# Gathering an embedding by position on 100 partitions, with the first norm on rows, instead of by sequence on 128 with transposes and column stores

**Trace summary.** The page is one execution under the profiler, slowest core; times in us unless marked ns, Lnnn a source line. Parts: engine busy times, 40 slices in busy tenths (PEclk is TensorE's granted clock), DMA queues, the critical chain, the costliest instruction groups (busy, mean ns, idle before and its releaser), DMA issues. The chain is left out here.

```text
span 1753.6 us, 29344 instructions
## 1 busy us (share of the span) xinstructions
PE 1464.1 (83%) x9713; PEld 762.1 (43%) x9713; DVE 975.0 (56%) x2925; ACT 822.1 (47%) x1347; POOL 318.9 (18%) x322
## 2 busy tenths in 40 slices
PE   3435443879997979996899887999899899999998
PEld 1211111853334934442465554666466533333332
DVE  3231111148885178885677764999455555555554
ACT  1132222137673147775788873666433333333332
POOL 7777750000000000002000003333255100000000
PEclk9655555989998989997899996999899879999999
DMA  4899998210000200002000000111000000000000
GB/s 69 44 56 64 54 47 29 67 51 1 1 2 15 85 5 2 1 1 76 1 2 2 2 2 21 49 48 48 28 0 0 0 7 19 19 25 19 19 19 31
DMA packets 61345, 45.21 MB, mean 26 GB/s; under 512 B 10042, under 2 KB 54211, under 8 KB 61112
## 3 DMA queue, kind: packets, MB, share of 16 engines
q1 hardware_dynamic: 54840, 37.25, 15.1%
q0 software_dynamic: 6400, 6.57, 5.9%
HBM read 21.96 MB, written 6.81 MB: 16 GB/s over the span
## 5 line engine op out<-in xcount | busy, mean ns | idle before, releaser
L493 POOL DMA_INDIRECT e_rows<-in_item_emb_dram,e_ids x200 | 188.9, 944 | 63.2 <-issue 60.0
L812 ACT ACTIVATE f_g<-f_pf,gelu_b 128x400 f32<-128x400 f32 x256 | 139.1, 601 | 17.2 <-PE f_pf L756 15.2
L1657 DVE TENSOR_SCALAR x_hm<-x_pf,x_b 128x512 f32<-128x512 f32 x100 | 75.1, 751 | 120.5 <-PE x_pf L1560 120.5
L674 PE MATMUL c_po<-region,toep 100*100 (+3 forms) x1024 | 120.5, 279 | 24.9 <-PEq L449 14.1
L1616 ACT ACTIVATE x_hm<-x_pf,x_b 128x512 f32<-128x512 f32 x100 | 68.7, 687 | 132.8 <-PE x_pf L1560 132.8
L674 PEld LDWEIGHTS c_po<-region,toep 100*100 100x100 f32 (+1 forms) x1024 | 116.9, 175 | 28.5 <-issue 28.3
L756 PE MATMUL f_pf<-f_z,d1c 64*64 64x400 f32 x1024 | 117.7, 532 | 0.0
L1560 PE MATMUL x_pf<-x_xn,x_w1c 64*128 64x512 f32 x400 | 114.8, 651 | 0.0
L858 DVE BATCH_NORM_STATS2 f_stats<-conv_out 100x6 f32<-100x64 f32 x512 | 108.6, 220 | 0.0
L1567 PE MATMUL x_po<-x_hm,x_w 128*64 128x512 f32 x400 | 107.6, 620 | 0.0
L970 POOL TENSOR_TENSOR a_wbase<-a_wbase,ident 128x128 f32<-128x128 f32 x2 | 1.2, 622 | 570.7 <-DMA a_wbase<-in_r_base_dram 570.7
(11 more groups left out here) (257 smaller groups left out, 3119.0 us busy)
## 6 DMA issues: line engine op xcount, KB each, us to landing
toep<-lag_kernels SPq DMA_DIRECT2D x32, 314.1 KB
region<-e_x SPq DMA_DIRECT2D x100, 64.0 KB
out_dram<-x_outs SPq DMA_DIRECT2D x25, 256.0 KB, 2.0
r_wa<-expert_w SPq DMA_DIRECT2D x64, 64.5 KB, 1.8
r_wb<-expert_w SPq DMA_DIRECT2D x64, 64.5 KB, 1.8
e_rows<-in_item_emb_dram,e_ids POOLq DMA_INDIRECT x200
expert_w<-in_r_w_dram SPq DMA_DIRECT2D x1, 2193.0 KB, 8.1
e_dft<-in_dft_dram SPq DMA_DIRECT2D x1, 315.6 KB
```

Of the source, the lines that this page charges most:

```text
L493: pool.indirect_dma_start(rows[:, t % SLOTS, q * HID:(q + 1) * HID], None, D["item_emb"], bass.IndirectOffsetOnAxis(ap=ids[:, token:token ...
L674: mm = pe.matmul(po[k][bank][0:NJ, (2 * po_par + ch) * NB:(2 * po_par + ch + 1) * NB], toep[0:rows, k, 2 * bank + ch, a:a + SEQ - 1:2], G. ...
L812: act.activation(g[:, n % 2, 2 * ck + par, :], pf[2 * ck + par][:, 0:COLS], ACT.Gelu, bias=G.gelu_b[:, layer, ck:ck + 1]).then_inc(gelu_do ...
L1657: dve.tensor_scalar(hm[:, 1, ck, :], pf[1][:, :], b1[:, ck:ck + 1], 0.0, ALU.add, ALU.max).then_inc(relu1, 1)
```

**Starting point.**

| | us |
|---|---|
| Time, median of 3 runs | 1756.18 (1745.62 to 1758.33) |
| Profiled execution's own time | 1755.39 |
| Its span, first to last instruction | 1753.6 |
| TensorE busy | 1464.1 (83%) |
| VectorE busy | 975.0 (56%) |
| ScalarE busy | 822.1 (47%) |
| GpSimd busy | 318.9 (18%) |
| Gathers on GpSimd, 200 of them | 188.9 |
| Mean granted TensorE clock | 0.888 |

**Task.**

```python
def _ln(x, w, b):
    u = jnp.mean(x, axis=-1, keepdims=True)
    s = jnp.mean((x - u) ** 2, axis=-1, keepdims=True)
    return w * (x - u) / jnp.sqrt(s + EPS) + b
# input_ids: 128 x 200, item_emb: 50001 x 64, pos_emb: 200 x 64
x = item_emb[input_ids] + pos_emb[None, :, :]
x = _ln(x, ln0_w, ln0_b)
for l in range(L):                                   # L = 2
    f = jnp.fft.rfft(x, axis=1, norm='ortho')
    w = (cw[l, :, :, 0] + 1j * cw[l, :, :, 1])[None]
    y = jnp.fft.irfft(f * w, n=seq_len, axis=1, norm='ortho')
    x = _ln(y + x, fln_w[l], fln_b[l])
    h = jax.nn.gelu(jnp.einsum('bsh,hf->bsf', x, d1_w[l]) + d1_b[l], approximate=False)
    h = jnp.einsum('bsf,fh->bsh', h, d2_w[l]) + d2_b[l]
    x = _ln(h + x, iln_w[l], iln_b[l])
```

**Patch.** The ids are laid out by position: partition j holds the ids of positions 2j and 2j+1 of all 128 sequences. GpSimd makes 256 gathers of 100 rows, one per sequence and parity of the position, 16 to a group of eight sequences, into one of three slots. VectorE adds the position's embedding to a whole group, takes the row statistics, and works out the reciprocal root by three turns of Newton's method; ScalarE writes every row's normalised channels straight into the region, a column at a time. The weight of the norm is multiplied into the first convolution's kernels, and its bias goes through the constant row, as in the second layer, so the first convolution also loads that row at each of its 16 steps. TensorE has only the preparation of kernels and weights left in this stage. The diff is cut to its core; a line of "..." marks what is left out.

```diff
+SEQ_IDS = 2 * NB
+EIGHT = 2 * SEQ_TILE
+GATHERS = 2 * EIGHT
+ROW_PAIRS = NB // EIGHT
+ROW_SLOTS = 3
+TINY = 1e-12 * HID
...
+def grouped(a):
+    return a.rearrange("p (g c) -> p g c", c=HID)
+class Rows:
+    def __init__(self, ctx, nc, G):
+        sb = lambda n, s, d=F32: ctx.enter_context(nc.sbuf_tensor("t_" + n, s, d))
+        sem = lambda n: G.ctx.enter_context(nc.semaphore("t_" + n))
+        self.ids, self.pos = sb("ids", [NJ, SEQ_IDS], I32), sb("pos", [NJ, PC])
+        self.rows = sb("rows", [NJ, ROW_SLOTS, EIGHT * PC])
+        self.stats = sb("stats", [NJ, GATHERS, 6])
+        self.diff, self.mean2, self.spread, self.total, self.trial = (
+            sb(n, [NJ, GATHERS]) for n in ("diff", "mean2", "spread", "total", "trial"))
+        self.guess, self.shift = sb("guess", [NJ, 2, GATHERS]), sb("shift", [NJ, 2, GATHERS])
+        self.ids_here, self.pos_here = sem("ids_here"), sem("pos_here")
+        self.rows_here = [sem(f"rows_here{i}") for i in range(ROW_SLOTS)]
+        self.summed, self.counted, self.chain = sem("summed"), sem("counted"), sem("chain")
+        self.normal_ready, self.applied = sem("normal_ready"), sem("applied")
+        self.links = 0
+    def gather(self, pool, G, first, last):
+        for i in range(first, last):
+            pair, q = i // GATHERS, i % GATHERS
+            if q == 0:
+                at_least(pool, self.applied, GATHERS * (pair - ROW_SLOTS + 1))
+            pool.indirect_dma_start(self.rows[:, pair % ROW_SLOTS, q * HID:(q + 1) * HID], None, G.dram["item_emb"],
+                                    bass.IndirectOffsetOnAxis(ap=self.ids[:, i:i + 1], axis=0)
+                                    ).then_inc(self.rows_here[pair % ROW_SLOTS], 16)
+    def normalise(self, dve, pair):
+        slot, k = pair % ROW_SLOTS, pair % 2
+        tokens = self.rows[:, slot, :].rearrange("p (b f) -> p b f", f=PC)
+        st, guess = self.stats, self.guess[:, k, :]
+        def follow(ins):
+            self.links += 1
+            ins.then_inc(self.chain, 1)
+            dve.wait_ge(self.chain, self.links)
+        dve.wait_ge(self.pos_here, 16)
+        dve.wait_ge(self.rows_here[slot], 16 * GATHERS * (pair // ROW_SLOTS + 1))
+        dve.tensor_tensor(tokens, tokens, self.pos[:].unsqueeze(1).to_broadcast([NJ, EIGHT, PC]),
+                          ALU.add).then_inc(self.summed, 1)
+        dve.wait_ge(self.summed, pair + 1)
+        for g in range(GATHERS):
+            dve.bn_stats(st[:, g, :], self.rows[:, slot, g * HID:(g + 1) * HID]).then_inc(self.counted, 1)
+        dve.wait_ge(self.counted, GATHERS * (pair + 1))
+        at_least(dve, self.applied, GATHERS * (pair - 1))
+        dve.tensor_tensor(self.mean2[:], st[:, :, 1], st[:, :, 4], ALU.add)
+        dve.tensor_tensor(self.spread[:], st[:, :, 2], st[:, :, 5], ALU.add)
+        follow(dve.tensor_tensor(self.diff[:], st[:, :, 1], st[:, :, 4], ALU.subtract))
+        follow(dve.scalar_tensor_tensor(out=self.total[:], in0=self.diff[:], scalar=HID / 4.0, in1=self.diff[:],
+                                        op0=ALU.mult, op1=ALU.mult))
+        follow(dve.scalar_tensor_tensor(out=self.total[:], in0=self.total[:], scalar=TINY, in1=self.spread[:],
+                                        op0=ALU.add, op1=ALU.add))
+        follow(dve.tensor_scalar(guess.bitcast(I32), self.total[:].bitcast(I32), -0.5, HALF_BITS, ALU.mult, ALU.add))
+        for turn in range(3):
+            follow(dve.scalar_tensor_tensor(out=self.trial[:], in0=guess, scalar=-0.5, in1=guess, op0=ALU.mult,
+                                            op1=ALU.mult))
+            follow(dve.tensor_tensor(self.trial[:], self.trial[:], self.total[:], ALU.mult))
+            follow(dve.scalar_tensor_tensor(out=guess, in0=self.trial[:], scalar=1.5, in1=guess, op0=ALU.add,
+                                            op1=ALU.mult))
+        dve.scalar_tensor_tensor(out=self.shift[:, k, :], in0=self.mean2[:], scalar=-0.5, in1=guess, op0=ALU.mult,
+                                 op1=ALU.mult).then_inc(self.normal_ready, 1)
+    def apply(self, act, G, pair):
+        slot, k = pair % ROW_SLOTS, pair % 2
+        act.wait_ge(self.normal_ready, pair + 1)
+        for g in range(GATHERS):
+            b, par = pair * EIGHT + g // 2, g % 2
+            act.activation(G.bp[0:NJ, par * HID:(par + 1) * HID, b], self.rows[:, slot, g * HID:(g + 1) * HID],
+                           ACT.Identity, bias=self.shift[:, k, g:g + 1],
+                           scale=self.guess[:, k, g:g + 1]).then_inc(self.applied, 1)
...
 def phase_embed(nc, G):
+    D, R = G.dram, G.rows
...
-                sp.wait_ge(cleared, 1)
-
-                def step(t, k):
-                    sp.wait_ge(x0_ready, t + 1)
-                    for q in range(PAIR_TILE):
-                        pair = t * PAIR_TILE + q
-                        sp.dma_start(G.bp[pair:pair + 1, :, :], x0[:, k, q * NB:(q + 1) * NB]).then_inc(stored[k], 16)
-                for t in range(NT):
...
+                sp.wait_ge(prep_copied, 4)
+                for l in range(LAYERS):
+                    sp.dma_start(G.lag_dram[l], lag[:, l, :]).then_inc(prep_out, 16)
+                sp.dma_start(G.rise_dram, rise[:]).then_inc(prep_out, 16)
+                sp.wait_ge(prep_out, 16 * (LAYERS + 1))
+                for t in range(2):
+                    load_toeplitz(sp, G, 0, t)
...
+                pool.wait_ge(R.ids_here, 16)
+                R.gather(pool, G, 0, ROW_PAIRS * GATHERS)
-                pool.wait_ge(ids_here, 16)
-
-                for t in range(NT):
-                    at_least(pool, z_turned, t + 1 - SLOTS)
-                    for q in range(TILE_TOKENS):
-                        token = t * TILE_TOKENS + q
-                        pool.indirect_dma_start(
-                            rows[:, t % SLOTS, q * HID:(q + 1) * HID], None, D["item_emb"],
-                            bass.IndirectOffsetOnAxis(ap=ids[:, token:token + 1], axis=0)
-                        ).then_inc(rows_here[t % SLOTS], 16)
...
-                    if exists(t, NT):
-                        pe.wait_ge(rows_here[t % SLOTS], 16 * TILE_TOKENS * (t // SLOTS + 1))
-                        at_least(pe, z_ready, t)
-                        for q in range(PAIR_TILE):
-                            mm = pe.transpose(pz[:, q * NB:(q + 1) * NB], rows[:, t % SLOTS, q * PC:(q + 1) * PC],
-                                              G.ident[:])
-                        mm.then_inc(z_turned, 1)
-                    if exists(m, NT):
-                        pe.wait_ge(z_ready, m + 1)
-                        at_least(pe, L.norm_done, m)
-                        pe.matmul(L.centered[:, :], G.center_m[:], z[:, :], start=True,
-                                  stop=True).then_inc(L.centered_ready, 1)
-                        pe_variance(pe, G, L, m)
-                run_unrolled(pe, NT, 1, step)
...
+                act.wait_ge(cleared, 1)
+                for pair in range(ROW_PAIRS):
+                    R.apply(act, G, pair)
+                    if pair == 2:
                         ssm_on_scalar(act)
-                    act_square(act, L, t)
-                    act_rstd(act, L, t)
-                    at_least(act, L.norm_done, t + 1)
-                    at_least(act, stored[k], 16 * PAIR_TILE * half(t, k))
-                    act.activation(x0[:, k, :], y[:, :], ACT.Identity, bias=G.vec[:, 1:2],
-                                   scale=G.vec[:, 0:1]).then_inc(x0_ready, 1)
...
+                    for l, b in ((0, 1), (1, 8)):
+                        dve.tensor_scalar(rise[:, l, :], rise[:, l, :], G.vec[0:HID, b:b + 1], gain[:, l:l + 1], ALU.add,
+                                          ALU.mult)
+                        dve.tensor_scalar(lag[:, l, :], lag[:, l, :], in_scale[:, l:l + 1], None,
+                                          ALU.mult).then_inc(prep_copied, 1)
...
-                        dve.wait_ge(z_turned, t + 1)
-                        at_least(dve, L.centered_ready, t)
-                        dve.tensor_tensor(z[:].rearrange("p (j b) -> p j b", b=NB),
-                                          pz[:, :].rearrange("p (j b) -> p j b", b=NB),
-                                          pos[:, ds(t * PAIR_TILE, PAIR_TILE)].unsqueeze(2).to_broadcast([128, PAIR_TILE, NB]),
-                                          ALU.add).then_inc(z_ready, 1)
-                    if exists(m, NT):
-                        dve.wait_ge(L.rstd_ready, m + 1)
-                        at_least(dve, x0_ready, m)
-                        dve.tensor_tensor(y[:, :], L.centered[:, :], L.rstd[:, :], ALU.mult).then_inc(L.norm_done, 1)
...
+                work = {0: (lags,), 1: (folds,), 2: ssm_on_vector[0:2], 3: ssm_on_vector[2:4]}
+                for pair in range(ROW_PAIRS):
+                    R.normalise(dve, pair)
+                    for part in work.get(pair, ()):
+                        part()
...
 def load_toeplitz(sp, G, layer, t):
```

(114 more changed lines are left out.)

**Outcome.** New time over old: 1.0261, so slower.

The changed kernel takes 1797.66 us (median of 4 runs, 1797.09 to 1803.09) against 1754.39 us before (median of 4 runs, one more than in the table ahead): slower by a ratio of 1.0261, 95% interval 1.0216 to 1.0305. The profiled execution took 1798.13 us, with a span of 1796.2 us.

A forecast was written before the change was run, and what follows sets the result against it. GpSimd's 256 gathers were to set the convolution's start: at 1.20 us each, 307 us plus a 19 us tail, starting at about 329 us, 18 us later; about 1 us more for loads. Predicted 1775 us, range 1732 to 1793.

The forecast's parts named there:

- The sign: Whole kernel: slower by over 1% held likeliest at 0.53, within 1% 0.27, faster by over 1% 0.20.
- what bounds the stage after the change: Embedding stage before the first convolution: VectorE's 9 us per group stay below its gathers' 16 to 20 us; GpSimd runs free.
- what the removed stores and norm were worth: Last gather to first convolution: 58 us shrink to a 19 us tail, so 39 us come back.
- 3 us of landing, 9 us of VectorE, 5 us of ScalarE and 2 us of handover: Tail after the last group of 16 gathers, before the first convolution: these four parts make 19 us.
- the price of a gather of 100 rows: GpSimd's 256 gathers: mostly fixed cost, 1.25 us if wholly fixed, 1.20 us if shrinking by a few per cent.
- the 329 us forecast: Start of the first convolution with gathers at 1.20 us, 307 us in all: about 329 us, 18 us later.
- a small load per step of the first convolution: First convolution: one more small load per step adds about 1 us; later stages keep their times.
- The rival with cheaper gathers: GpSimd's gathers: cost scales with rows, 0.74 us plus 0.30 us each, start at 288 us, kernel near 1733 us; faster 0.20.

**Why the prediction was wrong.**

**The main cause.** The change made the kernel slower because it replaced a stage limited by transfers with one limited by GpSimd, and lengthened GpSimd's row of work from 252 to 343 us: 256 gathers instead of 200 (70 us at the old price), each 1.33 us apart instead of 1.25 (20 us). Only 44 us came back at the end of the stage, between the last gather and the first convolution. The net, 47 us, is the delay of the first convolution and, to within 4 us, the growth of the span. With 56 of the changed kernel's gathers left out, the convolution started 74.5 us earlier and the kernel took 1727 us, less than the 1752.5 us of the kernel before run beside it; VectorE and ScalarE still did their work on every row. The sign was forecast right, the size was not: a loss of some 20 us was forecast, and it was 43 us.

**Right: what bounds the stage after the change.** The prediction said that GpSimd would run free of waits and set the start of the convolution. In the trace after, its idle time is issue but for 2.8 us at the start, the last gather's end is at 343.4 us, and the convolution starts 13.9 us behind it.

**Right, a little small: what the removed stores and norm were worth.** It put 39 us on the way from the last gather to the convolution; it was 44 us. Its 3 us of landing, 9 us of VectorE, 5 us of ScalarE and 2 us of handover measured 1.6, 6.5, 5.5 and 0.3 us. VectorE's small operations on 16 columns follow each other every 0.21 us, and its sixteen statistics overlap, 2.13 us in all instead of sixteen times 0.22. That most of the 58 us before was the backlog of the column stores is shown by the kernel before with one of its four stores per tile: the convolution then started 36.7 us earlier, 21 us behind the last gather, and these 21 us hold the norm of the last tiles and the last stores. Some 18 of the 36.7 us are rows that came late: before, the last tile's rows reached TensorE 19.9 us after the last gather's end, and with one store 1.5 us.

**Wrong: the price of a gather of 100 rows.** This is the step that failed. The prediction took the price as mostly fixed, which was right: from 96 to 128 rows it went from 0.920 to 0.944 us. From that it put 100 rows a few per cent below 128, at 1.20 us with issue. Measured was a median of 1.012 us plus 0.30 us of issue, and 1.33 us from one gather to the next in the mean: 256 x 0.13 = 33 us more than assumed. Less 5 us for the shorter end, the convolution started 28 us later than the 329 us forecast, and the kernel took 1798 us against 1775 us forecast. That is outside the range: by the prediction's own sum the price unchanged at 1.25 us gives 1788 us, and the top of the range, 1793 us, was 5 us above that. That fewer rows could cost more was not considered on either side. The start missed by 28 us and the time by 23 us; the 5 us between lie behind the start: that stretch was put at 1 us more, for a small load per step of the first convolution that no row stood behind, and it came out 4 us shorter. The first convolution alone, from the start of its first matrix product to that of its last, took 62.6 us instead of 60.7 us.

**What the dearer gather is not.** Padding the gathers of the changed kernel to 128 rows brought them back to 0.944 us, with VectorE's and ScalarE's new work beside them, and the kernel to 1782 us, which is still slower than before: the 56 gathers more are the larger part of the loss. Cutting the gathers of the kernel before to 100 rows brought those up to 1.009 us. So the row count makes the price, not contention, the order of the ids or the slots. The transfers recorded in the traces show how a gather is split: with 128 rows into 16 packets of 2,048 bytes, with 96 rows into 16 of 1,536 bytes, and with 100 rows into 10 packets of 2,560 bytes (ten rows each) and 6 of 40 bytes, in the changed kernel and in the kernel before alike. The Trainium skill, "DMA: Bandwidth & Descriptors", section "Why a DMA increments its semaphore by 16 and not by 1", says that a transfer is spread over the largest number of DMA engines up to 16 that divides the slowest dimension of both its sides, with 96 and 128 partitions going to 16 engines and 100 to 10, some direct copies that GpSimd issues excepted. The trace agrees, with 16 packets of rows against 10, and the three prices fall on the two sides of that rule. Why a gather in 10 pieces holds GpSimd 68 ns longer than one in 16 stays open: no other number of rows with such a split was run. The Trainium skill, "DMA: Bandwidth & Descriptors", section "Anatomy of one DMA — SWDGE (gpsimd) path", calls descriptor generation small and says that many descriptors can be emitted before the cost grows. The 24 ns for 32 rows more agree with the second, though a gather of 96 rows already held GpSimd for 0.920 us.

**The rival with cheaper gathers.** The prediction gave a fifth to a gain of over 1%, and named as the strongest way there a price that scales with rows, 0.74 us for 100. By that price 96 rows cost 0.71 us; the changed kernel with 96 rows in each gather took 0.920 us for one, which rules it out.

**Left open.** Three of the 256 gathers took about 2 us instead of 1.01, 3 us in all; three of 200 did so with 56 gathers left out, and with 100 rows in the kernel before none did. The stretch behind the convolution's start varied by 8 us between the kernels that were run (1434.9 to 1443.0 us), without order, and nothing is read from it.

**What to carry to other kernels.**

Count the instructions of a gather before its rows: where one indirect transfer fetches one row per partition, its price was nearly fixed here (0.920 us for 96 rows, 0.944 us for 128), and a layout with 100 partitions needs 28% more transfers than one with 128. Before removing a bottleneck, work out what the next engine in line would take by itself: the time between that engine's end and the bottleneck's (here 58 us) caps what can come back. When the number of rows in a transfer changes, measure one transfer of the new size: here 96 and 128 rows, which split into 16 equal packets, were cheaper than 100, which do not.

**What the runs showed of the hardware.**

- An indirect gather of rows of 256 bytes held GpSimd for 0.920 us with 96 rows, 1.012 us with 100 and 0.944 us with 128 (medians), plus 0.30 us of issue in each case. Its rows went in 16 packets with 96 and with 128 rows, and in 10 with 100, beside 6 packets of 40 bytes.
- In the changed kernel the rows of a gather landed 2.5 us after issue in the median, while its instruction is shown as 1.01 us. The Trainium skill, "Perfetto Trace Analysis", section "DMA Instruction — SWDGE (GPSIMD)", says that the profiler ends such an instruction when its descriptors are written and not when the data has moved; the trace agrees.
- Stores of 64 KB, each into a single partition, kept the DMA engines at a share of 1.02 between 120 and 180 us of the kernel before, while they, the gathers and loads of the convolution's kernels moved 64 GB/s. With a quarter of those stores the share was 0.16 at 33 GB/s.
